# Cross-attention and expert FFN on one core: a rebuilt prologue, padded projections and per-bank waits

## The diff under test

Head 0's maxima are taken in the same two-bank units as the others', starting at step 4 of the group loop instead of 3, and its row shifts go through DRAM like the others'. SyncE stores group g + 2 after it has loaded group g, with a semaphore for each parity, and loads head 1's keys in between. The rows of ones in `k_op` come by DMA. The two layernorms of `x`, and the layernorm and rms norm after attention, are each computed as one, with a Newton step on the reciprocal root. Six groups of the context are normalised by VectorE and the rest by GpSimd, where ScalarE had nine groups. `kw_sb`, `vw_sb` and `kn_t` are zero-padded to 128 rows. The 14 preparation steps move into the last head, with VectorE copying out; `load_ffn` holds the loads of the weights, unchanged, and is called after the loads issued in head 0. The row shift of a head now waits for its own store. A score matmul waits for the exponential that used its own bank.

```diff
-    MLAG = 3
+    MLAG = 4
     EARLY = 4
+    DN = 6
+    ONES = 640
...
+        w_nat = space1[:, 2 * E * F - 3 * F:2 * E * F].rearrange("p (i f) -> p i f", i=3)
+        b_nat = space2[:, 6656:6656 + 2 * F].rearrange("p (i c n) -> p i c n", i=2, c=FC)
...
+            def load_chunk(par, h, c):
+
+                load_k(par, h, *chunk(c), k_loaded[par][c])
 
             store_k(0)
             sp.wait_ge(S["q_stored"], 7 * 16)
             sp.wait_ge(S["rows_ready"], 1)
             load_q(q_max[0], 0, qm_loaded)
-            load_q(q_exp[0], 0, q_loaded)
+            store_k(1)
 
             for gi in range(NB):
                 n0, w = group(gi)
-                if gi >= 1:
-                    store_k(gi)
-                sp.wait_ge(S["k_stored"], 48 * (gi + 1))
+                sp.wait_ge(kg_stored[gi % 2], 48 * (gi // 2 + 1))
                 if gi >= 2:
                     sp.wait_ge(kg_loaded[gi % 2], 64 * (gi // 2))
                 load_k(0, 0, n0, w, kg_loaded[gi % 2])
-                if gi == 2:
+                if gi + 2 < NB:
+                    store_k(gi + 2)
+                if gi == 4:
                     sp.wait_ge(qm_loaded, 32)
-                    sp.wait_ge(S["rows_ready"], 2)
                     load_q(q_max[1], 1, qm_loaded)
-            for c in range(NC):
-                load_k(1, 1, *chunk(c), k_loaded[1][c])
+                if gi == 6:
+                    load_chunk(1, 1, 0)
+                if gi == 8:
+                    load_q(q_exp[0], 0, q_loaded)
+                if gi == 10:
+                    load_chunk(1, 1, 1)
+            load_chunk(1, 1, 2)
...
+                if h >= 2:
+                    sp.wait_ge(mrow_loaded, 32 * (h - 1))
                 sp.dma_start(m_parts[par].rearrange("s (g p c) -> p s g c", g=2, p=128),
                              mparts_all[:, h, :, :].rearrange("p s (g c) -> p s g c", g=2)).then_inc(m_stored, 16)
-                sp.wait_ge(m_stored, 16 * h)
+                sp.wait_ge(m_stored, 16 * (h + 1))
...
+            step(g.memset(ones_t[:, :], 1.0))
+            pool.sem_inc(S["ones_ready"], 1)
...
+            step(g.memset(kn_t[L:128, :, :], 0.0))
+            step(g.memset(kn_t[L:L + 1, :, :], 1.0))
...
+            def ctx_norm(gi):
+
+                if gi == DN:
+                    pool.wait_ge(S["cstat_ready"], 2)
+                for j in range(gi * GT, min(gi * GT + GT, NT)):
+                    ins = g.tensor_scalar(ctx_sb[:, j, :], ctx_sb[:, j, :], stat[:, 0, j:j + 1],
+                                          stat[:, 3, j:j + 1], ALU.subtract, ALU.mult)
+                ins.then_inc(S["cn_pool_ready"], 1)
...
+                for gg in range(2):
+                    act.dma_start(k_op[i][KR * gg:KR * gg + QR, :].rearrange("r (b n) -> r b n", n=ONES),
+                                  ones_t[:, :].unsqueeze(1).to_broadcast([QR, NM // ONES, ONES])).then_inc(S["ones_in"], 16)
...
-            for a in range(TA):
-
-                act.wait_ge(S["zt_ready"], a + 1)
-                ins = s.activation(tmp[:, a, :], zt[:, a, :], ACT.Square, accum_out=gs[:, 0, a:a + 1])
-            ins.then_inc(S["sq_done"], 1)
-            act.wait_ge(S["ms_done"], 1)
-            s.activation(rx[:, 1, :], gs[:, 0, :], ACT.Sqrt).then_inc(S["sd2_done"], 1)
...
-            stats(x_sb, LN_EPS)
-            dve.wait_ge(S["sd_done"], 1)
-            normalise(z_sb, x_sb, 0)
-            stats(z_sb, LN_EPS)
-            dve.wait_ge(S["sd_done"], 2)
-            link(v.reciprocal(rx[:, 1, :], rx[:, 1, :]))
-            for a in range(TA):
-                v.tensor_scalar(z_sb[:, a, :], z_sb[:, a, :], mvx[:, a, 0:1], rx[:, 1, a:a + 1],
-                                ALU.subtract, ALU.mult).then_inc(S["z_ready"], 1)
+            stats(x_sb, 1.0 + LN_EPS, LN_EPS * LN_EPS).then_inc(S["bn_done"], 1)
...
+                link(v.tensor_tensor(t, r, r, ALU.mult))
+                link(v.tensor_tensor(t, t, val, ALU.mult))
+                link(v.tensor_scalar(t, t, -0.5, 1.5, ALU.mult, ALU.add))
+                link(v.tensor_tensor(r, r, t, ALU.mult))
...
-            def first_block(b):
-
-                kb, a = b // TA, (b % 2) * (TA // 2) + b % TA // 2
-                w = max_block(kb)[1]
-                dve.wait_ge(mb0_done, b + 1)
-                v.tensor_reduce(blockmax[0][:, a, kb:kb + 1], MX[:, mx_bank(b), 0:w], axis=AX.X,
-                                op=ALU.max).then_inc(mx0_done, 1)
...
+            for u in range(UNITS):
+                max_unit(0, 0, u)
+            max_unit(1, 1, 0)
+            max_final(0, 0)
...
+            def prep_evac(i, k):
+
+                dve.wait_ge(S["prep_ps"], i + 1)
+                bank = MU[:, 0, :]
+                if k < 3:
+                    ins = v.tensor_copy(w_t[:, k, :], bank)
+                elif k < 5:
+                    ins = v.tensor_scalar(b_t[:, k - 3, :], bank, LORA, None, ALU.mult)
+                elif k == 5:
+                    v.tensor_copy(b2_t[:, :], bank[:, 0:D])
+                    v.tensor_copy(a_t[:, :, :].rearrange("p m n -> p (m n)"), bank[:, 128:128 + 2 * E * R])
+                    ins = v.tensor_copy(gate_t[:, :], bank[:, 384:384 + E])
+                else:
+                    ins = v.tensor_scalar(w2e[:, k - 6, :], bank, LORA, None, ALU.mult)
+                ins.then_inc(S["prep_ready"], 1)
...
-                p.matmul(SCB[:, 2 + gi % 2, 0:w], kw_sb[:, :], kn_t[:, gi % KNR, 0:w],
+                p.matmul(SCB[:, 1 + gi % 2, 0:w], kw_sb[:, :], kn_t[:, gi % KNR, 0:w],
...
+                    stream = [lambda u=u: max_unit(0, 0, u) for u in range((st - MLAG) * 4, (st - MLAG + 1) * 4)]
...
-                if n >= 2:
-                    pe.wait_ge(exp_done, n - 1)
                 for hf in range(2):
                     rows = slice(KR * hf, KR * (hf + 1))
+                    if n + hf >= 3:
+                        pe.wait_ge(exp_done, n + hf - 2)
...
-                    stream = [lambda: None] * 12 + [left_transposes] + [lambda: None] * 46
+                    stream = [lambda: None] * 12 + [left_transposes, lambda: None]
+                    for i, k in enumerate(PREP):
+                        stream += [lambda i=i, k=k: prep(i, k), lambda: None, lambda: None]
+                    stream += [lambda: None] * (59 - len(stream))
```

More of the change, by code:

```diff
@@ L65, in xattn_ffn @@
     LAG = 3
-    MLAG = 3
+    MLAG = 4
     EARLY = 4
+    DN = 6
+    ONES = 640
     TE = EARLY * GT
     KNR = 4
-    WSTEPS = 6 + E
+    PREP = [3, 4, 5, 0, 1, 2] + list(range(6, 6 + E))
     TERMS = [(i, j) for i in range(3) for j in range(3)][:128 // R]
@@ L252, in xattn_ffn @@
         kg_loaded = [sem(f"kg_loaded{i}") for i in range(2)]
+        kg_stored = [sem(f"kg_stored{i}") for i in range(2)]
         y_loaded = sem("y_loaded")
@@ L408, in _ @@
             head_loads(H - 2, 0, False)
+            store_sums(H - 2, 0)
+            sp.wait_ge(y_stored[0], 64 * (H // 2 + 1))
+            sp.wait_ge(y_stored[1], 64 * (H // 2))
+            for i in range(2):
+                sp.dma_start(y_num[0:D - DH, i, :], y_parts[i, 0:H - 1, 0:DH, :]).then_inc(y_loaded, 16)
+            sp.dma_start(y_den, y_parts[:, 0:H - 1, DH, :].rearrange("i h t -> h i t")).then_inc(y_loaded, 16)
             sp.wait_ge(S["bt_split"], 1)
@@ L465, in block_mask @@
                                      pattern=[[w, m.shape[1]]], channel_multiplier=-1))
+            g.memset(kw_sb[L:128, :], 0.0)
+            step(g.memset(vw_sb[L:128, :], 0.0))
+            pool.sem_inc(S["pad_ready"], 1)
             step(g.memset(ident[:, :], 0.0))
@@ L478, in _ @@
                 g.memset(q_max[i][:, :], 0.0)
[L479 to L485, removed]
+                step(g.memset(q_exp[i][:, :], 0.0))
+            pool.sem_inc(S["rows_ready"], 1)
+            block_mask(head_mask, DH)
+            block_mask(left_mask, NL)
+            pool.sem_inc(S["masks0_ready"], 1)
             for e in range(E):
@@ L509, in left_max_copy @@
                 g.tensor_copy(blockmax[par][:, :, NB:NB + 1], left_max[:, :, bass.ds(h, 1)]).then_inc(lm_ready, 1)
[L511 to L532, removed]
@@ new lines, in ctx_norm @@
+            def ctx_norm(gi):
[5 more added lines that the diff above has]
+                ins.then_inc(S["cn_pool_ready"], 1)
+            for gi in range(NB):
+                n0, w = group(gi)
+                c, o = gi // 2, (gi % 2) * MB
+                pool.wait_ge(S["k_hi"], gi + 1)
+                pool.wait_ge(S["k_copied"], gi + 1)
+                g.tensor_tensor(split_r[:, gi % 2, 0:w], split_r[:, gi % 2, 0:w],
+                                k_split[c % 2][:, 0, o:o + w], ALU.subtract).then_inc(S["k_res"], 1)
+                if DN <= gi + 3 < NB:
+                    ctx_norm(gi + 3)
+                pool.wait_ge(S["k_mid"], gi + 1)
+                g.tensor_tensor(k_split[c % 2][:, 2, o:o + w], split_r[:, gi % 2, 0:w],
```

(177 more changed lines are left out.)

188 lines of the change are left out of this document (55 added, 133 removed).

## The computation

```python
x = x + xattn(layernorm(x), ctx)       # xattn itself applies a second layernorm (with gain and bias) to x, and one to ctx
#   q = xn @ q_w + q_b; k = ctxn @ k_w + k_b; v = ctxn @ v_w + v_b
#   y = softmax(q k^T / sqrt(8)) v     # per head, 1024 queries against 6404 keys
x = x + ffn(layernorm(x))              # ffn itself applies an rms norm with gain norm_w
#   per expert: h1 = t w1^T + 2 (t a1^T) b1^T; h3 likewise
#   out_e = (silu(h1) h3) (w2^T + 2 a2^T b2^T); summed with the top-2 router weights
```

## Baseline

| what | before |
|---|---|
| median of 3 runs | 1223.73 us (1222.97 to 1227.43) |
| the profiled execution's own time | 1224.29 us |
| its span in the trace | 1222.5 us |
| busy: PE, DVE, ACT, POOL | 91%, 88%, 82%, 14% |
| granted TensorE clock, mean | 0.965 |
| granted clock at 20-30, 30-40, 40-50, 50-60, 60-70, 70-80 us | 0.88, 0.50, 0.50, 0.76, 0.93, 0.73 |
| 1025-1040 us (last head): PE, ACT busy | 13.51, 15.00 us |
| 1045-1060 us (last head, `y_products`): PE, ACT busy | 14.84, 8.64 us |

### Its profile

How to read it: one execution, slowest core, us unless ns; L and a number is a source line. 1 busy time by engine, 2 the same in 40 slices (tenths; PEclk the granted TensorE clock), 3 DMA queues, 4 the chain that set the end, 5 groups by cost and what they waited for, 6 DMA issues and landing times.

```text
span 1222.5 us, 26596 instructions
## 1 busy us (share of the span) xinstructions
PE 1114.6 (91%) x10748; PEld 419.0 (34%) x10760; DVE 1076.7 (88%) x1254; ACT 1000.5 (82%) x1855; POOL 170.0 (14%) x215
## 2 busy tenths in 40 slices
PE   1887888999999999999999999999999998968997
PEld 1444322232322223232323232322223222434776
DVE  7777799999999999999999999999999980036997
ACT  1574477999999999999999999999999999756442
POOL 6445300000000000000000000000000000002886
PEclk9688699999999999999999999999999999979999
DMA  6322200110101010101011111101010107002100
GB/s 165 118 81 73 63 22 17 43 33 27 36 24 43 17 44 17 43 17 44 17 49 25 45 30 30 36 24 43 17 43 17 32 13 123 1 1 101 69 22 18
DMA packets 48450, 51.51 MB, mean 42 GB/s; under 512 B 23479, under 2 KB 37997, under 8 KB 48199
## 3 DMA queue, kind: packets, MB, share of 16 engines
q1 hardware_dynamic: 47375, 49.75, 15.8%
q10 hardware_dynamic: 952, 0.07, 0.1%
HBM read 38.99 MB, written 10.80 MB: 41 GB/s over the span
## 4 chain that ended last, share of the span: by engine, by line
DVE 68%; PE 12%; SPq 4%; ACT 4%; issue 4%; DMA 4%; POOL 3%; POOLq 0%; DVEq 0%
DVE space L938 61%; PE AC L1301 4%; POOL probs L596 3%; PE PS L1288 3%; ACT probs L754 3%; DVE k_op L1095 3%; DMA k_parts<-space 2%; SPq L333 2%; PE PS L1209 1%; SPq L345 1%; SPq L335 1%; DVE x_sb L1082 1%; PE PS L1449 1%; DMA v_all<-la_parts 1%; DVE mvx L817 1%
## 5 line engine op out<-in xcount | busy, mean ns | idle before, releaser
L754 ACT ACTIVATE probs<-PS 128x512 f32<-128x512 f32 x1600 | 868.1, 595 | 63.1 <-PE PS L1288 51.9
L938 DVE TENSOR_REDUCE space<-PS 128x2 f32<-128x984 f32 x780 | 856.1, 1177 | 6.5 <-PE PS L1209 6.2
L1301 PE MATMUL AC<-probs,v_head 128*32 128x256 f32 x6400 | 509.5, 392 | 2.8 <-ACT probs L754 0.6
L1288 PE MATMUL PS<-q_exp,k_op 64*128 64x512 bf16 x1600 | 313.3, 388 | 19.6 <-ACT probs L754 15.3
L1209 PE MATMUL PS<-k_op,q_max 64*128 64x492 bf16 (+1 forms) x1560 | 292.2, 371 | 17.0 <-DVE space L938 17.0
L1301 PEld LDWEIGHTS AC<-probs,v_head 128*32 128x32 f32 x6400 | 128.0, 108 | 253.5 <-issue 140.2
L1288 PEld LDWEIGHTS PS<-q_exp,k_op 64*128 64x128 bf16 x1600 | 77.3, 93 | 351.8 <-ACT probs L754 331.1
L1209 PEld LDWEIGHTS PS<-k_op,q_max 64*128 64x128 bf16 x1560 | 89.2, 109 | 57.8 <-DVE space L938 36.2
L596 POOL TENSOR_TENSOR probs<-k_op 128x512 f32<-128x512 f32 x64 | 79.6, 1276 | 132.4 <-ACT k_op L795 132.0
L558 POOL TENSOR_TENSOR mparts_all<-negmax,zero 128x8 bf16<-128x8 f32 x15 | 3.0, 200 | 649.8 <-DVE negmax L946 649.8
L916 DVE TENSOR_REDUCE space<-PS 128x1 f32<-128x492 f32 (+1 forms) x104 | 64.2, 665 | 23.4 <-PE PS L1194 23.2
(11 more groups left out here) (207 smaller groups left out, 464.0 us busy)
## 6 DMA issues: line engine op xcount, KB each, us to landing
k_op<-k_parts SPq DMA_DIRECT2D x30, 312.0 KB
k_op<-k_parts SPq DMA_DIRECT2D x30, 192.0 KB
k_parts<-space SPq DMA_DIRECT2D x36, 128.0 KB, 2.4
k_op<-k_parts SPq DMA_DIRECT2D x30, 96.0 KB
v_all<-la_parts SPq DMA_DIRECT2D x24, 96.0 KB
space<-lb_parts SPq DMA_DIRECT2D x16, 128.0 KB, 7.4
q_parts<-space SPq DMA_DIRECT2D x7, 256.0 KB, 3.0
q_max<-q_parts SPq DMA_DIRECT2D x32, 56.0 KB
```

The costliest lines, as they stand in the source:

```text
L754: s.activation(probs[:, j % PR, hf * HALF:(hf + 1) * HALF], ST[:, st_bank(h, j, hf), :], ACT.Exp).then_inc(exp_done, 1)
L938: v.tensor_reduce(blockmax_v[par][:, c, kb, :], MU[:, u % 2 * 2:u % 2 * 2 + 2, 0:w], axis=AX.X, op=ALU.max).then_inc(mx_done, 1)
L1288: p.matmul(ST[:, st_bank(h, j, hf), :], k_op[par][rows, j * 128:(j + 1) * 128], q_exp[par][rows, :], start=True, stop=True).then_inc(st_do ...
L1301: ins = p.matmul(AC[32 * q:32 * q + VW, c0:c1], v_head[par][:, j, :], probs[:, j % PR, hf * HALF + c0:hf * HALF + c1], start=(k == 0 and p ...
```

## On the chip

The edit hardly moved the run time (-0.36%).

| what | before | after |
|---|---|---|
| median, 20 runs each on the same chip | 1225.58 us | 1222.58 us |
| lowest and highest of the 20 | 1222.97, 1230.45 | 1210.03, 1225.24 |
| ratio after to before | | 0.9964, 95% interval 0.9946 to 0.9982 |
| the profiled execution's own time, span in the trace | 1224.29, 1222.5 us | 1211.17, 1209.4 us |
| mean granted TensorE clock of the profiled execution | 0.965 | 0.968 |

The change gained 0.4%, and the median lies 13.6 us above the top of the forecast range. The 20 times after fall into two groups with nothing between: four from 1210.0 to 1212.0 us (mean granted clock 0.967 to 0.970) and sixteen from 1220.1 to 1225.2 us (0.949 to 0.961). No such split is in the times before.

A forecast was written before the change was run, and what follows sets the result against it. VectorE's maxima were taken to bound the kernel from first unit to last head. From 1223.7 us, less 33 (prologue), plus 7 (last head), less 2.5 (joined norm), it gave 1195 us, range 1184 to 1209.

The forecast's parts named there:

- The last head: Last head: preparation moved in adds 8.5 us of matmuls and perhaps 3.5 of transposes; with 4 to 5 us slack, ScalarE loses 7.
- The prologue: Start up to head 2's first unit: that unit comes near 165 us instead of 198.02, 33 us gained.
- The part after attention: After attention: the layernorm and rms norm joined into one save about 2.5 us.
- the wait for stores: Prologue, SyncE: 22.9 us of standing for stores to land goes, with stores two groups ahead.
- the first unit: Prologue: head 0's first two-bank maximum on VectorE comes near 44 us.
- four units: Prologue, head 0: about 4.9 us for four units, limited by TensorE and by issue.
- the 52 units: Head 0's maxima as two-bank units: done near 108 us.
- The middle heads: Middle heads: half-hidden waits, own-bank or not, give nothing, as VectorE has no idle time there.
- The other side: Prologue at half clock, old 6.4 us pace, only the norm's 7 us won, 12 us lost later: 1229 us; slower given 0.02.

## Looking back

### Why the prediction was wrong

Forecast were 1195 us, in 1184 to 1209; measured are 1222.58 us, for 1225.58 before. Two steps failed. The last head was to lose 7 us and lost 21.7 in a trace of the larger group of runs, 11.4 of them by a fall of TensorE's clock. The prologue was to win 33 us and won 22.1. The part after attention was to win 2.5 us and won 0.5 to 1.2. The runs with the higher mean clock still took 1209.6 to 1212.1 us, above the range. Point by point:

**The main cause: the last head's TensorE clock.** The prediction priced what moved into the last head as TensorE work, 12 us less 4 to 5 us of slack, so 7 us lost. That step left out who would wait for whom. The two additions of the head sums on VectorE had been free; now they queue behind 14 copies of weights, the second of them takes 2.29 us for 1.21, and TensorE, busy without a gap in the 30 us before, stands 1.27 us for them. In one traced run the granted clock then fell from full speed (2.4 GHz) to half (0.50, 1.2 GHz) for some 27 us, in which TensorE sets the pace; 20 of 30 runs of this kernel are like it in time and mean clock (1220.1 to 1225.2 us, 0.949 to 0.961, against 1209.6 to 1212.1 us, 0.965 to 0.970). Two traces of the same kernel with the same stand show what the fall costs: at full clock 1211.17 us, at half clock 1224.30 us, 11.4 us of the difference in the last head. With the additions moved ahead by four and by three preparation steps and nothing else changed, the kernel took 1208.96 us (ratio to before 0.9877) and none of 16 runs of four kernels with that edit has the slow time; the four traced ones hold clock 1.00 from 1000 to 1060 us. With the preparation's TensorE work cut to about a quarter and the additions left where they were, the stand was 1.84 us, the traced run had the half clock behind it, and all five runs had the low mean clock (0.950 to 0.959). That the fall goes with the stand is shown by moving the additions; what makes the clock fall in one run and not in the next is not.

The Trainium skill's TensorE: Matmul & The Clock Gate (Part 1) says that the throttled state is the default and that activity releases it. The traces agree as to the two levels, and in the 1224.30 us run the clock returned while TensorE was busy. But it was 0.52 in 1035 to 1060 us, with TensorE busy in 24.85 of the 25 us, and 0.68 in the 5 us after: busy time alone did not release it for some 27 us.

**The sum of the last head.** From the last maxima to the first operation after it the kernel before took 101.1 us, the changed one 122.8 us in the 1224.30 us run. Of the 21.7 us, 11.4 are the clock, 2.7 the stand and what hangs on it (111.4 us in the 1211.17 us run against 108.7 us once the additions come early), 6.4 the preparation's work on TensorE (102.3 us with the early additions and its matmuls and transposes cut to about a quarter), and 1.2 the rest. The 7 us of the prediction thus fit the work alone: three quarters of it cost 6.4 us, 5.5 us of the median.

**The prologue: right in kind, too high by half.** The prediction had the wait for stores go (22.9 us before; no longer among SyncE's waits) and the first unit, one VectorE maximum over two PSUM banks, at 44 us; it came at 45.2. But four units were to come every 4.9 us and took 5.7: the 52 units took 74.2 us (45.22 to 119.4) where 64 were expected, with 16.1 us of VectorE waiting for TensorE and 17.0 us of TensorE's weight loads waiting for the keys. So 22.1 us were won, not 33. The prediction had the pace limited by TensorE and by the issue of DMA requests; GpSimd, to which the change gives the normalisation of seven of the 13 context groups, was not in it. The path of the group loop in the profiled run shows three owners in turn. Its chain in order (start us, us, what):

```profile
48.65 1.17 POOL space L533
49.81 2.64 POOL space L524 x4
52.46 1.17 POOL space L538
...
65.43 1.15 POOL space L533
...
70.38 1.37 POOL v_head L541
...
72.07 1.15 POOL space L533
...
78.95 1.46 SPq L311
80.45 0.46 SPq L313
80.95 0.80 SPq L311
81.80 0.45 SPq L313
...
107.05 1.66 DMA k_op<-k_parts
```

Up to 77 us GpSimd, whose two subtractions and four normalisations take 4.98 us a group (1.17 + 2.64 + 1.17); two of its groups also clear a `v_head` buffer (L541) and take 6.64 us (65.43 to 72.07). Then SyncE, whose three stores and four loads take 4.7 us a group, and which requests head 1's first keys between the groups, 3.3 us from 78.95 us on (the four SPq lines) and 2.65 us from 102.17 us on; then the landing of the last loads. Of these only head 1's requests were tried: taken from SyncE they gave 2.8 us. GpSimd's part is read from the trace and not tested.

**The middle heads: right.** 57.38 us a head in both kernels. The change also lets each score matmul wait only for the exponential of its own bank. That gave nothing that shows: with the additions early, the time was 1208.89 us with the old wait and 1208.96 us with the new one. VectorE sets the pace in the middle heads, and in the last head ScalarE's waits for scores were 17.6 us with the old wait and 18.3 with the new.

**The tail: right in the part, wrong in the sum.** The joined norm saved 3.1 us (first statistic to first transpose 7.35 us before, 4.26 after; forecast 2.5). From the first statistic to the end the kernel before took 135.22 us, the changed one 134.06 us in the 1211.17 us run and 134.77 us in the 1224.30 us run, so 1.2 and 0.5 us of the saving reached the end. In the 1211.17 us run the projections behind the norm took 0.5 us longer, the store and load of their parts 1.4, and the experts 99.6 us as before. The last sums ahead of the norm also ran 1.05 us longer; these stand in the last head's sum above.

**The other side.** The prediction's way to 1229 us had a half clock and a costlier last head among its terms, but with the half clock in the prologue. A half clock did come there too, 0.50 in 110 to 120 us and 0.59 in 120 to 140 us of the profiled run; VectorE, which sets the pace there, was busy in 9.79 of the 10 and 19.58 of the 20 us, so at most 0.6 us were lost to it in this run; the one that cost time came in the last head.

### What to carry to other kernels

When work is moved beside a packed engine, list what now queues behind it on the other engines, not only what it costs: here two additions that had been idle-time work became the thing TensorE waited for. A stand of about a microsecond in the middle of a TensorE-bound stretch can cost nine times its length through the clock (11.4 us for 1.27 here), so place small producers a few steps ahead of their consumer. And look at every time of a kernel and its mean clock before believing one trace: the profiled execution showed the 1211 us kernel, the median was the other one.

### What the runs showed of the hardware

A stand of TensorE of 1.27 us, after more than 30 us of packed work, was followed by the half clock in one of two traced runs, and 20 of 30 runs are like that one in time and mean clock; it lasted about 27 us (1036 to 1063 us) although TensorE was busy in 24.85 of 25 us there. In the kernel before, a stand of TensorE of 1.59 us at 1016 us was followed by a clock of 0.74 in 1015 to 1020 us, and it was back at 1.00 by 1025 us. The length of the stand alone does not tell how long the half clock stays.

VectorE's second addition of the head sums, of 15 rows, took 1.21 us alone in the kernel before and 2.29 us in the changed one, where it met GpSimd's addition of a weight tile (L587), which itself took 2.18 us for its usual 1.27. VectorE's first addition, of 120 rows, kept its time (1.23 and 1.22 us) though it ran beside the same GpSimd instruction. The Trainium skill's SBUF — State Buffer (Who interferes with whom) says that a VectorE instruction with two SBUF inputs contends with a GpSimd instruction that reads SBUF, the two sharing a port pair. The trace agrees: VectorE's second addition and GpSimd's each have two such inputs and both grew. The 1.08 us that VectorE's grew by (2.29 - 1.21) are most of the 1.27 us that TensorE stood; no run took GpSimd's addition away alone.
